# Two attentions and five norms: parts of queries and keys made by other engines, and inverse roots by ScalarE

## The edit

In the first attention, for groups 1 to 3, the joining of the queries goes from VectorE to GpSimd. It becomes a plain addition, since ScalarE now scales `q_h` with a column `q_first` that holds the scale with the sign of the row. The keys' high part goes from VectorE to ScalarE, at step 5, and VectorE makes the low part at step 6. In the second attention, head 1's high part of the queries is taken by ScalarE ahead of the loop and its low parts by VectorE in steps 1 and 2, the weights of head 3 are split sooner, and head 3's keys are projected at step 2 of head 1, not at step 1. The inverse roots of all norms are made by ScalarE as exp(-0.5 ln(x)), in place; two loads of ScalarE's table for it are added behind the GELUs and behind the SiLUs.

```diff
-        def pool_rstd(pool, n, tiles):
-            pool.wait_ge(sem("var_ready"), n)
-            pool.tensor_tensor(rstd[:, tiles], var_eps[:, tiles], power[:, 0, tiles],
-                               ALU.pow).then_inc(sem("rstd_ready"), 1)
-
-        def pool_rstd_twice(pool, n, tiles):
-            pool.wait_ge(sem("var_twice"), 2 * n)
-            pool.tensor_tensor(twice[:, :, tiles], twice[:, :, tiles], power[:, :, tiles],
-                               ALU.pow).then_inc(sem("rstd_ready"), 1)
+        def root(act, x, n):
+
+            act.activation(x, x, ACT.Ln).then_inc(sem("rstd_log"), 1)
+            act.wait_ge(sem("rstd_log"), n)
+            act.activation(x, x, ACT.Exp, scale=-0.5).then_inc(sem("rstd_ready"), 1)
+
+        def act_rstd(act, n, of, tiles):
+            act.wait_ge(sem("var_ready"), n)
+            root(act, var_eps[:, tiles], of)
+
+        def act_rstd_twice(act, n, of, tiles):
+            act.wait_ge(sem("var_twice"), 2 * n)
+            root(act, twice[:, :, tiles], of)
...
-                    q_scale = float(A_HD) ** -0.5
+                    act.wait_ge(sem("a_x"), 48)
+                    act.activation(q_first[:, :], halves[:, 0:1], ACT.Copy,
+                                   scale=float(A_HD) ** -0.5).then_inc(sem("a_q_first"), 1)
+
+                    def take_keys_high(g):
+                        act.wait_ge(sem("a_xb_in"), keys_turn(g) + 1)
+                        if g >= 2:
+                            act.wait_ge(sem("a_scores"), A_GPAIRS * (g - 1))
+                        act.activation(k_h[g % 2][:, :], xb, ACT.Copy).then_inc(sem("a_k_hi"), 1)
 
                     def take_queries(g):
+                        if g == 0:
+                            act.wait_ge(sem("a_q_first"), 1)
                         act.wait_ge(sem("a_xb_in"), queries_turn(g) + 1)
                         if g >= 2:
 
                             act.wait_ge(sem("a_q"), g - 1)
-                        act.activation(q_h[g % 2][:, :], xb, ACT.Copy, scale=q_scale)
+                        act.activation(q_h[g % 2][:, :], xb, ACT.Copy, scale=q_first[:, 0:1])
...
+                        if at == 5 and g < A_GROUPS - 1:
+                            take_keys_high(g + 1)
...
+                    for n in range(2):
+                        act_rstd_twice(act, n + 1, n + 1, half(n))
                     evac_act(act, 0, sem("a_turn2"), ln1w, ln1b)
...
-                        v.wait_ge(sem("a_xb_in"), keys_turn(g) + 1)
-                        v.tensor_copy(k_h[g % 2][:, :], src).then_inc(sem("a_k_hi"), 1)
+                        if g == 0:
+                            v.wait_ge(sem("a_xb_in"), keys_turn(g) + 1)
+                            v.tensor_copy(k_h[0][:, :], src).then_inc(sem("a_k_hi"), 1)
                         v.wait_ge(sem("a_k_hi"), g + 1)
                         ins = v.tensor_tensor(k_l[g % 2][:, :], src, k_h[g % 2][:, :].bitcast(F32), ALU.subtract)
                         ins.then_inc(sem("a_k_lo"), 1)
                         v.wait_ge(sem("a_k_lo"), g + 1)
                         v.sem_inc(sem("a_xb_out"), 1)
-
-                    def join_queries(g):
-                        v.wait_ge(sem("a_xb_out"), queries_turn(g) + 1)
-                        v.scalar_tensor_tensor(out=qT[g % 2][:, :], in0=q_h[g % 2][:, :].bitcast(F32),
-                                               scalar=halves[:, 0:1], in1=q_second[g % 2][:, :],
-                                               op0=ALU.mult, op1=ALU.add).then_inc(sem("a_q"), 1)
...
-                    join_queries(0)
+                    v.tensor_tensor(qT[0][:, :], q_h[0][:, :].bitcast(F32), q_second[0][:, :], ALU.add).then_inc(sem("a_q"), 1)
...
-                        if at == 5 and g < A_GROUPS - 1:
+                        if at == 6 and g < A_GROUPS - 1:
                             take_keys(g + 1)
-                        if at == 6 and g < A_GROUPS - 1:
-                            join_queries(g + 1)
...
+                    for g in range(1, A_GROUPS):
+                        pool.wait_ge(sem("a_xb_out"), queries_turn(g) + 1)
+                        if g >= 2:
+                            pool.wait_ge(sem("a_scores"), A_GPAIRS * (g - 1))
+                        pool.tensor_tensor(qT[g % 2][:, :], q_h[g % 2][:, :].bitcast(F32), q_second[g % 2][:, :],
+                                           ALU.add).then_inc(sem("a_q"), 1)
...
-                            if i < 2 and h + 2 < B_H:
-                                project(h + 2, i)
+                            if (i == 2 * (i // 2) if h == 1 else i < 2) and h + 2 < B_H:
+                                project(h + 2, i // 2 if h == 1 else i)
...
+                    split_qk(3)
+                    split_head(1, 0)
...
-                        if i == 1 and h + 1 < B_H:
+                        if i == 1 and 0 < h < B_H - 1:
                             split_head(h + 1, 0)
                         if i == 1 + h % 2 and h + 1 < B_H:
                             split_head(h + 1, 1)
-                        if i == 2 and h + 3 < B_H:
+                        if i == 2 and 0 < h < B_H - 3:
...
+                    def split_second(c):
+                        v.wait_ge(sem("b_qk_hi"), c + 3)
+                        v.tensor_tensor(qk_l[1][c][:, :], qk[c][:, :], qk_h[1][c][:, :].bitcast(F32),
+                                        ALU.subtract).then_inc(sem("b_qk_lo"), 1)
...
+                        if s in (1, 2):
+                            split_second(s - 1)
...
                     for h in range(B_H):
-                        if h + 1 < B_H:
+                        if 0 < h < B_H - 1:
                             split_heads(h + 1)
...
                         if e >= 2:
                             copy(e - 2)
+                    act.preload_act_table_set(EXP_LN)
                     copy(MOE_D - 2)
                     copy(MOE_D - 1)
+                    act_rstd(act, 4, 8, slice(0, 1))
```

More of the change, by code:

```diff
@@ L85, in build_program @@
         iota = sb("iota", [P, 8])
-        power = sb("power", [P, 2, NT])
         shift = sb("shift", [P, NT])
@@ L99, in build_program @@
         var_eps = sb("var_eps", [P, NT])
-        rstd = sb("rstd", [P, NT])
         twice = sb("twice", [P, 2, NT])
@@ L141, in norm_apply @@
         def norm_apply(v, own, first, src, dst, ready=None, by=None):
-            by = rstd if by is None else by
+            by = var_eps if by is None else by
             for t in range(NT):
@@ L234, in build_program @@
             halves = sb("a_halves", [P, 2], ctx=lay)
+            q_first = sb("a_q_first", [P, 1], ctx=lay)
             qT = [sb(f"a_qT{i}", [P, S], F32R, ctx=lay) for i in range(2)]
@@ L577, in _ @@
                     pool.memset(one[:, :], 1.0).then_inc(sem("a_zeroed"), 1)
-                    pool.memset(power[:, :, :], -0.5).then_inc(sem("a_zeroed"), 1)
+                    pool.sem_inc(sem("a_zeroed"), 1)
                     pool.memset(val[:, :, :, :], 0.0).then_inc(sem("a_zeroed"), 1)
@@ L592, in _ @@
                                        ALU.subtract).then_inc(sem("b_wv_lo"), 1)
-                    for n in range(2):
-                        pool_rstd_twice(pool, n + 1, half(n))
         LAG = 3
@@ L877, in _ @@
                     out_head(B_H - 1)
+                    for n in range(2):
+                        act_rstd(act, n + 1, n + 3, half(n))
                     evac_act(act, 1, sem("b_turn2"), ln2w, ln2b)
@@ L997, in _ @@
                                                ALU.subtract).then_inc(sem("m_up_lo"), 1)
-                    pool_rstd(pool, 1, half(0))
-                    pool_rstd(pool, 2, half(1))
         rotary.close()
@@ L1209, in _ @@
                     ins.then_inc(sem("m_moves"), 1)
+                    for n in range(2):
+                        act_rstd_twice(act, n + 3, n + 5, half(n))
                 @blk.vector
@@ L1281, in _ @@
                                            ALU.subtract).then_inc(sem("c_win_lo"), 1)
-                    pool_rstd_twice(pool, 3, half(0))
-                    pool_rstd_twice(pool, 4, half(1))
         later.close()
@@ L1584, in _ @@
                                            scale=cols[:, DP, m:m + 1]).then_inc(sem("c_dx"), 1)
+                    act_rstd(act, 3, 7, slice(0, 1))
                 @blk.vector
@@ L1691, in _ @@
                     v.wait_ge(sem("rstd_ready"), 7)
-                    v.tensor_scalar(res[:, NT - 1, :], pre[:, 0, :], mv[:, 0, 0:1], rstd[:, 0:1],
+                    v.tensor_scalar(res[:, NT - 1, :], pre[:, 0, :], mv[:, 0, 0:1], var_eps[:, 0:1],
                                     ALU.subtract, ALU.mult).then_inc(sem("c_res"), 1)
@@ L1739, in _ @@
                             times_c(n - 2)
-                    pool_rstd(pool, 3, slice(0, 1))
         lay = ExitStack()
@@ L1848, in _ @@
                     v.wait_ge(sem("rstd_ready"), 8)
-                    v.tensor_scalar(done[:, :], total[:, :], mv[:, 0, 0:1], rstd[:, 0:1],
```

(4 more changed lines are left out.)

## What the kernel has to compute

```python
x = _layernorm(x + attention_0(x, w_qkv, w_o))      # 16 heads of 16, causal softmax
x = _layernorm(x + block_0(x, ...))
x = _layernorm(x + mamba(x, ...))                   # RMS norm, conv, selective scan, 512 channels, 16 states
x = _layernorm(x + moe_8(x, Wr, Wg, Wu, Wd))        # 8 experts, top 2, SiLU

def block_0(h):
    a = attention(layernorm(h, ln1_w, ln1_b))       # 16 heads of 128, biases, rotary, causal softmax
    h = h + a
    return h + moe_4(layernorm(h, ln2_w, ln2_b))    # 4 experts, top 2, GELU
```

## Where the time went without the edit

| measured | value |
|---|---|
| median of 3 runs | 465.67 us (464.93 to 466.26) |
| the profiled execution: its own time | 465.85 us |
| its span on the slowest core (the other cores) | 464.1 us (457.7 to 463.8) |
| granted TensorE clock of that core, mean | 0.985 |
| TensorE busy | 426.3 us (92%) |
| VectorE busy | 292.7 us (63%) |
| ScalarE busy | 297.7 us (64%) |
| GpSimd busy | 200.6 us (43%) |

### One profiled run, no edit

One profiled execution on the slowest core, in us unless ns is written; L12 is line 12 of the kernel. 1 busy time (PEld: TensorE's weight loads), 2 busy tenths in 40 slices (PEclk: granted clock), 3 DMA queues, 4 the chain that ended last, 5 costly groups with the idle time before them and its releaser, 6 DMA issues. The chain is left out here.

```text
span 464.1 us, 7743 instructions; the slowest of 8 cores (457.7 to 464.1 us)
## 1 busy us (share of the span) xinstructions
PE 426.3 (92%) x2570; PEld 308.2 (66%) x2570; DVE 292.7 (63%) x765; ACT 297.7 (64%) x697; POOL 200.6 (43%) x189
## 2 busy tenths in 40 slices
PE   3989898898898999999999899999989898899996
PEld 1556556575676878788787787769765465655454
DVE  0475657647885866858677220457757889998422
ACT  1576675821568898998998753067436999994121
POOL 2000000032977777788687310113410799995000
PEclk9998898999998999999999999999999999999999
DMA  7900000013043212113100000060010297000000
GB/s 190 266 3 1 2 0 2 1 31 85 25 125 127 47 44 69 47 24 91 45 1 1 2 1 0 1 179 20 1 48 0 90 286 262 0 1 1 0 3 11
DMA packets 15916, 24.76 MB, mean 53 GB/s; under 512 B 4431, under 2 KB 8419, under 8 KB 15620
## 3 DMA queue, kind: packets, MB, share of 16 engines
q1 hardware_dynamic: 15876, 24.26, 18.3%
HBM read 24.11 MB, written 0.14 MB: 52 GB/s over the span
## 5 line engine op out<-in xcount | busy, mean ns | idle before, releaser
L920 DVE CUSTOM_DVE_ANT_0 psum<-psum,b_future 128x128 f32<-128x128 f32 (+1 forms) x64 | 32.0, 499 | 49.3 <-PE psum L704 48.2
L961 POOL TENSOR_TENSOR b_qk_l<-b_qk,b_qk_h 128x512 fp32r<-128x512 f32 x32 | 40.7, 1285 | 20.3 <-ACT b_qk_h L829 19.5
L898 DVE SCALAR_TENSOR_TENSOR b_part<-psum,b_bqk,b_rope 64x512 f32<-64x512 f32 x64 | 48.0, 750 | 2.3
L844 ACT ACTIVATE b_pr<-psum,b_nmax 128x128 f32<-128x128 f32 (+1 forms) x64 | 33.9, 530 | 19.8 <-DVE b_nmax L920 19.7
L1543 ACT ACTIVATE c_decays<-c_reach,c_nega 128x512 f32<-128x512 f32 x64 | 43.7, 714 | 1.7 <-DVE c_hs L1665 0.2
L953 POOL TENSOR_TENSOR b_qk<-b_part 128x512 f32<-128x512 f32 x32 | 41.0, 1293 | 8.2 <-DVE b_part L898 8.1
L1422 PEld LDWEIGHTS psum<-ident,c_scaled 128*128 128x128 f32 x256 | 27.4, 141 | 21.0 <-POOL c_scaled L1714 14.0
L543 DVE TENSOR_REDUCE a_nmax<-psum 128x2 f32<-128x256 f32 (+3 forms) x32 | 26.3, 822 | 21.6 <-PE psum L359 21.2
L1422 PE MATMUL psum<-ident,c_scaled 128*128 128x128 f32 x256 | 35.0, 279 | 4.9 <-POOL c_scaled L1714 2.5
L483 ACT ACTIVATE a_pr<-psum,a_nmax 128x128 f32<-128x128 f32 (+3 forms) x64 | 33.1, 524 | 5.9 <-DVE a_nmax L543 5.4
L849 ACT ACTIVATE b_pr<-b_pr,b_rsum 128x128 f32<-128x128 f32 (+1 forms) x64 | 35.8, 559 | 0.0
(11 more groups left out here) (256 smaller groups left out, 1138.1 us busy)
## 6 DMA issues: line engine op xcount, KB each, us to landing
b_wqk<-in_b_wqk SPq DMA_DIRECT2D x16, 256.0 KB, 3.1
d_up<-in_d_wup SPq DMA_DIRECT2D x8, 512.0 KB, 14.0
b_wv<-in_b_wv SPq DMA_DIRECT2D x8, 256.0 KB, 2.8
b_wo<-in_b_wo SPq DMA_DIRECT2D x1, 2048.0 KB, 12.2
d_dn<-in_d_wdn SPq DMA_DIRECT2D x8, 256.0 KB, 14.2
a_wqkv<-in_a_wqkv SPq DMA_DIRECT2D x4, 384.0 KB, 5.8
b_rope<-in_b_rope SPq DMA_DIRECT2D x1, 1024.0 KB, 8.7
m_up<-in_m_wup SPq DMA_DIRECT2D x4, 256.0 KB, 3.1
```

Source lines behind the costliest of these rows:

```text
L844: act.activation(pr[s % (LAG + 1)][:, 0:w], sc[s % 2][:, 0:w], ACT.Exp, bias=nmax[:, s:s + 1], scale=-1.0, accum_out=ssum[:, s:s + 1]).the ...
L898: ins = v.scalar_tensor_tensor(out=t[lo:lo + half_p, 1, :], in0=xb_of(h, c)[hi:hi + half_p, :], scalar=bqk[lo:lo + half_p, c, 1, h:h + 1], ...
L920: v.tensor_tensor_reduce(out=x, in0=x, in1=future[:, S - w:S], scale=1.0, scalar=-LEAST, op0=ALU.add, op1=ALU.min, accum_out=nmax[:, s:s + ...
L961: pool.tensor_tensor(qk_l[h % 2][c][:, :], qk[c][:, :], qk_h[h % 2][c][:, :].bitcast(F32), ALU.subtract).then_inc(sem("b_qk_lo"), 1)
```

## Measured

Run time went down by 1.3%.

The changed kernel takes 459.19 us, median of 4 runs (457.90 to 461.31), against 465.97 us beside it (median of 4; 465.67 without the one of 513.90). The ratio is 0.9869, 95% interval 0.9845 to 0.9894: 1.3% faster, or 6.1 us by the ratio.

The account below looks back on a forecast made before the run. TensorE was taken as the bound in the first attention, and nearly full after the second attention's start. Savings of 2.1 + 1.1 + 0.8 = 4.0 us off 465.67 gave 461.7 us, range 459.0 to 464.5.

Parts of the forecast that it names:

- The term of 2.1 us for the first attention: At three group changes, taking two steps off VectorE shortens TensorE's waits, 0.5 to 0.9 us each, 2.1 us in all.
- The rival: Second attention's start: VectorE becomes bound, costing 2 to 3 us; falling clock eats first attention's gain; 467.2 us; slower 0.05.
- The term of 1.1 us for the second attention: At its start, head 1's earlier parts end TensorE's wait some 0.9 us sooner; head 3's earlier weight split adds 0.2.
- The term of 0.8 us for the roots: Inverse roots on ScalarE: two places save 0.5 us each, three about nothing, the last may lose 0.2; together 0.8 us.
- the 0.2 of the forecast: At the last inverse root, 0.2 us may be given back to the table load ahead of the last copies.

## Looking back

### Why the prediction came out as it did

The forecast was 461.7 us, and 459.19 us were measured, faster as forecast, 0.2 us inside the lower edge of the range of 459.0 to 464.5. The direction was right, and two of the three places gave about what was told for them; the largest term, the first attention's, was mis-sized because the clock was left out of it, and in the other two the time came from other steps than told. That the total stayed in the range owes something to luck.

**The main cause.** The first attention's part makes the gain: put alone into the old kernel, it took the mean span of undisturbed cores (mean granted clock 0.978 or more) from 460.1 to 457.4 us and the longest from 464.3 to 460.6. It works twice. TensorE waits less for VectorE: a core at full clock needs 65.2 us from the first to the last row maximum instead of 66.7. And TensorE keeps its clock: in the old kernel four of eight cores lost it, for 3.4 us at half of its rate, at each of the three changes of group, and needed 71.2 to 72.8 us. Every such fall costs about 1.5 us, (71.2 - 66.7) / 3. In the traces with the part no core has more than one there, and most have none. Since the kernel's time is that of the slowest core, the falls count nearly whole. That it is the clock, and not only VectorE's earlier release, is shown by a run in which VectorE kept all its work and TensorE was given matmuls that nobody needs: the falls went too, on all eight cores, and a stretch of 71.2 us became 68.1 although there was more to do.

**The term of 2.1 us for the first attention was mis-sized.** The prediction took 0.5 to 0.9 us at each change of group from the waits of one core, and "no more, since the rest is TensorE's own work". On cores that kept the clock the waits gave 0.5 us each, 1.5 in all (66.7 to 65.2). The rest was TensorE's own work at half clock: on the old kernel's slowest core eight turns took 1.89 us, on the changed kernel's 1.06. The granted clock of 0.91 stood in the very row that the prediction read (43 to 62 us), and the spans of all cores, 457.7 at a clock of 0.998 beside 464.1 at 0.985, would have told that half of the chip paid something that the other half did not. On the slowest core of each profile the stretch went from 71.3 to 67.8 us, since the later one still lost the clock twice, at 22 and at 73 us. The Trainium skill, "TensorE: Matmul & The Clock Gate", Part 1, has the rule: an idle array is throttled, activity releases it, and the outcome differs from run to run with the phase of a free-running monitor. The trace agrees that the outcome differs: of two cores of one execution, with the same waits of 0.44 to 0.45 and 0.59 us, one lost the clock and the other did not. That the phase decides it, no run here shows.

**The rival had the sign of the clock wrong.** It let the granted clock fall as TensorE's gaps close, and eat the first attention's gain. Where the gaps closed the clock rose: from 0.91 to 1.00 between 43 and 62 us, and that was the larger part of the gain on the cores that had lost it (4.5 of 6 us). At the start of the second attention it did fall, from 1.00 to 0.90 over 17 us, but there TensorE had got a longer gap, of 2.58 us.

**The term of 1.1 us for the second attention was of the right size, for another reason.** The wait of TensorE for head 1's low parts fell from 1.78 to 0.83 us, as forecast. Directly behind it, head 3's first projection waits 2.58 us, where it had waited 0.71 for its weights: VectorE, now with two more parts of 0.68 and 0.98 us, is late with head 2's rotation, whose bank the projection needs. Counted from the last apply step of the first norm (the last of VectorE's four steps that apply it), head 1's scores begin 1.0 us sooner, and the projection behind them 0.9 us later. That is the bound that the prediction named as its rival, and it did take the sooner scores back. The weights that GpSimd splits sooner bring nothing either; it then idles 4.9 us. With the part alone the mean span was 1.0 us shorter all the same (460.1 to 459.1). Two things show. VectorE's four apply steps of the next norm, at 130 us, meet GpSimd's two-input operations once or twice less, at 1.37 us instead of 0.41 each time: 0.95 us or more. And three of the old kernel's eight cores lose the clock at 142 us, which costs them 1.2 us (169.6 against 168.4 us from the first norm to the last exponential); with the part alone the six undisturbed cores that were traced lose it between 124 and 130 us instead and need only 167.9 to 168.1 us. How the 1.0 us is divided among these and the shifted waits was not told apart. The Trainium skill, "GPSIMD Engine Reference", "Key points", says that GpSimd shares its SBUF interfaces with VectorE and contends with VectorE instructions in a two-port mode or with two inputs in SBUF; the long steps beside GpSimd's work (1.37 us, and 0.98 instead of 0.68) agree, though no run here shows which mode VectorE was in.

**Part of the first gain is given back there.** In the changed kernel every core loses the clock at some time between 120 and 128 us, where no core of the old one did. Without the second attention's part the undisturbed cores do too and need 169.3 to 169.6 us from the first norm to the last exponential, against 168.4 on five cores before; with both parts most need 168.0 to 168.2. What brings the fall to this place is open: with the roots alone three of six undisturbed cores had it, and with either attention's part alone all lost the clock between 119 and 130 us. In the changed kernel, filling the 2.58 us wait with matmuls removed the fall and saved no time (153.6 to 153.7 us from the first to the last exponential on five of six cores, against 153.0 on the slowest core without the filling), which fits VectorE, busy for 15.15 of 17 us, as the bound of that stretch.

**The term of 0.8 us for the roots was near the sum, with its parts misplaced.** The two steps of ScalarE take 0.45 us from start to end where GpSimd took 1.11. Put alone into the old kernel, they made the first norm 0.65 us shorter and the second, from which nothing was expected, 0.35, together 1.0. The third was expected to give 0.5 and gives 0: its second half's root delays two apply steps, but TensorE has 4.7 us of matmuls that begin with the first half, and does not wait for the second. At the end of the kernel the table load of 1.28 us ahead of the last copies holds the last products back by 0.3 us, near the 0.2 of the forecast, but the shorter wait for the last root (0.51 against 0.67 us) and an equally sooner start of the last experts return it, so that nothing is lost there. Means of whole spans show only 0.3 us for the roots (460.1 to 459.8), since falls of the clock at 120 to 123 us took 1.1 to 3.6 us from three of the six undisturbed cores traced. The Trainium skill, "ScalarE: Activation LUTs", "What ACT_TABLE_LOAD costs", has 1283 ns for the load; the trace agrees (1.28 us).

### What to carry to other kernels

Before costing a change on several cores, list the span and the granted clock of every core: where they fall into two kinds, find the stretch that parts them, because the slow kind sets the time and a small gap closed there can be worth several times its length (here 0.5 us by the waits and 2.0 us with the clock, at each change of group). Look for TensorE's short gaps ahead of each fall, not only for long ones. When work moves to an engine that is 80% busy in a stretch (VectorE, 13.85 of 17 us here), follow what stands behind it in that engine's program, since the next wait may be longer than the one removed.

### What the runs showed of the hardware that was not expected

- Behind waits of 0.44, 0.17 and 0.59 us the clock fell to 0.50 on four of eight cores, and behind the same gaps it stayed at 1.00 on the others. Four matmuls of 128x512 put into the gaps kept it on all eight.
- VectorE's `TENSOR_SCALAR` of 128x256 f32 took 0.41 us alone and about 1.37 us while GpSimd ran a `TENSOR_TENSOR` of 128x512. Where VectorE's two low parts met GpSimd's split of the weights, one of them took 0.98 us, not 0.68, and GpSimd's step 1.73 us, where the old kernel had 1.27.
- Removing a fall of the clock at 120 us brought no time: the stretch took 153.6 to 153.7 us and not 153.0. VectorE's four apply steps then met GpSimd's work twice on every core, where they had met it once or not at all.
